# One-operand denominators, an earlier root table, and another order of the middle in a transformer block

### What is the reference?

```python
mod = (_silu(L0_c) @ L0_wmod).reshape(L0_c.shape[0], 6, 1, -1)
sa, ca, ga, sb, cb, gb = (mod[:, 0], mod[:, 1], mod[:, 2], mod[:, 3], mod[:, 4], mod[:, 5])
...
h = _layernorm(x, axis=-1) * (1 + ca) + sa
x = x + ga * _L0_attn_ref(h, L0_attn_w_qkv, L0_attn_b_qkv, L0_attn_w_o, L0_attn_b_o)
h = _layernorm(x, axis=-1) * (1 + cb) + sb
x = x + gb * _L0_ffn_ref(h, L0_ffn_W_gate, L0_ffn_W_up, L0_ffn_W_down)
```

### What was edited?

`denominators` of the first four units replaces one scalar_tensor_tensor on both columns by two tensor_scalar instructions, one for each column, whose second scalar is the sum's column. `root_table` (a square root on a constant, which makes ScalarE load that table) moves from ahead of the second norm to behind `exponents(11)` and `scale_probs(10)`. The order of calls in the middle changes on four engines; `modulate(27)` goes from ahead of `denominators(11)` to behind `normalise(0)`. The diff is cut to its core; the last hunk of TensorE's list, most of VectorE's and most of ScalarE's are shortened.

```diff
@@ GpSimd
             multiply_mod(4)
-            tail_diagonal(0)
             multiply_mod(5)
             multiply_mod(6)
+            tail_diagonal(0)
             multiply_mod(7)
@@ ScalarE
             scale_probs(10)
+            root_table()
+            scale_probs(11)
             sum_mod(9)
-            scale_probs(11)
-            weight_hi(16)
-            sum_mod(10)
             probs_hi(10)
             variance_root(0)
+            probs_hi(11)
+            sum_mod(10)
+            normalise_half(0)
             sum_mod(11)
-            probs_hi(11)
-            normalise_half(0)
+            group_hi(5)
             scale_ready()
-            group_hi(5)
...
             weight_hi(19)
-            root_table()
+            weight_hi(20)
             variance_root(1)
@@ VectorE, denominators
-                    V.scalar_tensor_tensor(out=den[:, u, :], in0=tail_e[:, u, :], scalar=float(TAIL_KEYS), in1=sums[:, u, :],
-                                           op0=ALU.mult, op1=ALU.add)
+                    for i in range(2):
+                        V.tensor_scalar(den[:, u, i:i + 1], tail_e[:, u, i:i + 1], float(TAIL_KEYS), sums[:, u, i:i + 1],
+                                        ALU.mult, ALU.add)
@@ VectorE
             denominators(0)
+            modulate(16)
+            denominators(1)
+            modulate(17)
             value_lo(0)
-            denominators(1)
-            modulate(16)
             mask_scores(2)
             mask_scores(3)
             row_max(2)
             row_max(3)
-            modulate(17)
+            denominators(2)
+            probs_lo(0)
             modulate(18)
-            denominators(2)
+            modulate(19)
             denominators(3)
...
+            denominators(10)
+            group_lo(4)
             residual_scale(0, 0)
-            denominators(10)
-            modulate(27)
+            probs_lo(8)
+            residual_add(0, 0)
             denominators(11)
-            residual_add(0, 0)
-            probs_lo(8)
+            probs_lo(9)
             residual_scale(0, 1)
-            probs_lo(9)
+            residual_stats(0, 0)
             residual_add(0, 1)
-            residual_stats(0, 0)
             residual_stats(0, 1)
             norm_by_root(0)
             normalise(0)
+            modulate(27)
             probs_lo(10)
-            group_lo(4)
             probs_lo(11)
@@ TensorE
             values(0, 1)
+            values(0, 2)
             scores(0)
-            values(0, 2)
...
             output_products(0, 1, 0)
             output_products(0, 1, 1)
+            group_values(5)
             probs_transpose(10)
-            group_values(5)
             probs_transpose(11)
```

More of the change, by code:

```diff
@@ L557, in _ @@
             query_hi(0)
+            key_hi(0)
+            key_hi(1)
             query_hi(1)
-            key_hi(0)
             query_hi(2)
             query_hi(3)
-            key_hi(1)
             weight_hi(11)
@@ L565, in _ @@
             key_hi(3)
+            silu_to_psum()
             exponents(0)
@@ L568, in _ @@
             exponents(1)
-            silu_to_psum()
             sum_mod(0)
+            sum_mod(1)
             scale_probs(0)
-            sum_mod(1)
             scale_probs(1)
             sum_mod(2)
+            exponents(2)
             probs_hi(0)
-            exponents(2)
+            value_hi(1)
             exponents(3)
+            scale_probs(2)
             sum_mod(3)
-            value_hi(1)
+            sum_mod(4)
+            scale_probs(3)
+            value_hi(2)
             probs_hi(1)
-            scale_probs(2)
-            scale_probs(3)
-            sum_mod(4)
+            sum_mod(5)
             exponents(4)
-            probs_hi(2)
-            sum_mod(5)
-            value_hi(2)
             sum_mod(6)
+            exponents(5)
             sum_mod(7)
             weight_hi(12)
-            exponents(5)
             value_hi(3)
             weight_hi(13)
+            probs_hi(2)
             probs_hi(3)
             scale_probs(4)
-            scale_probs(5)
             tail_sum()
             weight_hi(14)
+            scale_probs(5)
             exponents(6)
+            group_hi(0)
             exponents(7)
             probs_hi(4)
-            group_hi(0)
+            group_hi(1)
+            weight_hi(15)
+            probs_hi(5)
             scale_probs(6)
-            group_hi(1)
-            probs_hi(5)
+            group_hi(2)
             scale_probs(7)
-            group_hi(2)
+            gate_row_evac(ga_row, 0, 0, GA_BANKS[0])
             exponents(8)
-            gate_row_evac(ga_row, 0, 0, GA_BANKS[0])
             gate_row_evac(ga_row, 1, 1, GA_BANKS[1])
+            exponents(9)
             probs_hi(6)
-            exponents(9)
+            sum_mod(8)
             group_hi(3)
-            weight_hi(15)
             probs_hi(7)
@@ L617, in _ @@
             scale_probs(9)
-            sum_mod(8)
-            probs_hi(8)
             group_hi(4)
             exponents(10)
+            probs_hi(8)
+            weight_hi(16)
             probs_hi(9)
@@ L651, in _ @@
             mlp_input_hi(1, 3)
-            weight_hi(20)
             A(tail_e[:, 0, 0:1], tail_e[:, 0, 0:1], ACT.Silu)
@@ L923, in mlp_input_split @@
                                 ).then_inc(h2_upper, 1)
+            key_lo(0)
             query_lo(0)
             query_lo(1)
-            key_lo(0)
             query_lo(2)
+            key_lo(1)
             query_lo(3)
-            key_lo(1)
             key_lo(2)
+            key_lo(3)
             mask_scores(0)
@@ L935, in _ @@
             row_max(1)
-            key_lo(3)
             denominators(0)
+            modulate(16)
+            denominators(1)
+            modulate(17)
             value_lo(0)
-            denominators(1)
-            modulate(16)
             mask_scores(2)
@@ L944, in _ @@
             row_max(3)
-            modulate(17)
+            denominators(2)
+            probs_lo(0)
             modulate(18)
-            denominators(2)
+            modulate(19)
             denominators(3)
             mask_scores(4)
-            probs_lo(0)
             value_lo(1)
             row_max(4)
-            modulate(19)
             modulate(20)
+            mask_scores(5)
+            probs_lo(1)
+            row_max(5)
+            denominators(4)
             modulate(21)
-            probs_lo(1)
+            value_lo(2)
             modulate(22)
[L958 to L961, removed]
             modulate(23)
@@ L964, in _ @@
             denominators(5)
+            mask_scores(6)
+            mask_scores(7)
             probs_lo(2)
-            mask_scores(6)
+            row_max(6)
             probs_lo(3)
-            row_max(6)
-            mask_scores(7)
             row_max(7)
             modulate(24)
+            group_lo(0)
+            probs_lo(4)
             denominators(6)
+            group_lo(1)
             denominators(7)
-            probs_lo(4)
             mask_scores(8)
-            group_lo(0)
-            group_lo(1)
             row_max(8)
             probs_lo(5)
+            group_lo(2)
             mask_scores(9)
-            group_lo(2)
             row_max(9)
@@ L987, in _ @@
             denominators(9)
-            mask_scores(11)
             probs_lo(6)
             group_lo(3)
+            row_max(10)
+            mask_scores(11)
             probs_lo(7)
-            row_max(10)
             row_max(11)
+            denominators(10)
+            group_lo(4)
             residual_scale(0, 0)
-            denominators(10)
-            modulate(27)
+            probs_lo(8)
+            residual_add(0, 0)
             denominators(11)
-            residual_add(0, 0)
-            probs_lo(8)
+            probs_lo(9)
             residual_scale(0, 1)
-            probs_lo(9)
+            residual_stats(0, 0)
             residual_add(0, 1)
-            residual_stats(0, 0)
             residual_stats(0, 1)
@@ L1011, in _ @@
             mlp_input_scale(0)
+            mlp_input_lo(0, 0)
             mlp_input_split(0)
-            mlp_input_lo(0, 0)
             mlp_input_lo(0, 2)
@@ L1028, in _ @@
             mlp_input_lo(1, 0)
+            mlp_input_split(1)
             mlp_input_lo(1, 2)
-            mlp_input_split(1)
             weight_lo(20)
@@ L1289, in _ @@
             values(1, 1)
+            values(1, 2)
             scores(2)
-            values(1, 2)
+            values(1, 3)
             probs_transpose(0)
-            values(1, 3)
+            probs_transpose(1)
             values(2, 0)
-            probs_transpose(1)
             values(2, 1)
+            values(2, 2)
             scores(4)
-            values(2, 2)
             probs_transpose(2)
@@ L1302, in _ @@
             values(3, 1)
+            probs_transpose(3)
             values(3, 2)
-            probs_transpose(3)
             values(3, 3)
             scores(6)
+            attention_gate_row(0)
```

(11 more changed lines are left out.)

### What did one profiled run look like?

How to read it: one execution, slowest core, us unless ns; L and a number is a source line. 1 busy time by engine, 2 the same in 40 slices (tenths; PEclk the granted TensorE clock), 3 DMA queues, 4 the chain that set the end, 5 groups by cost and what they waited for, 6 DMA issues and landing times.

```text
span 333.5 us, 4585 instructions; the slowest of 8 cores (328.6 to 333.5 us)
## 1 busy us (share of the span) xinstructions
PE 307.0 (92%) x1638; PEld 257.5 (77%) x1638; DVE 245.2 (74%) x412; ACT 194.5 (58%) x347; POOL 60.6 (18%) x42
## 2 busy tenths in 40 slices
PE   6996999898699965999999999999999999999994
PEld 2775888676477755689888888888888888888883
DVE  3996897399988996877877777778656666666624
ACT  2873546698679978638755555555555555555420
POOL 0000000899566690200000000000000000000003
PEclk9999799999899987999999999999999999999999
DMA  7999999956999398213878687878864565500003
GB/s 191 293 340 325 331 326 316 345 184 196 259 295 329 124 302 322 82 69 113 276 237 255 242 271 255 252 260 247 268 200 141 185 196 182 193 0 0 2 0 126
DMA packets 20190, 71.10 MB, mean 213 GB/s; under 512 B 2628, under 2 KB 2628, under 8 KB 20168
## 3 DMA queue, kind: packets, MB, share of 16 engines
q1 hardware_dynamic: 19730, 70.79, 65.8%
q10 hardware_dynamic: 438, 0.02, 0.1%
HBM read 69.75 MB, written 1.05 MB: 212 GB/s over the span
## 4 chain that ended last, share of the span: by engine, by line
PE 69%; DVE 11%; DMA 6%; ACT 6%; issue 3%; SPq 2%; DVEq 2%; ACTq 0%
PE ps L1359 21%; PE ps L1363 11%; PE ps L1080 10%; PE ps L1081 10%; PE ps L1082 10%; DMA raw<-w_qk 6%; PE ps L1276 2%; SPq L296 2%; DVE raw L742 2%; DVE den L855 1%; DVEq L857 1%; ACT vt_h L551 1%; PE ps L1182 1%; PE ps L1278 1%; DVE ps L833 1%
## 5 line engine op out<-in xcount | busy, mean ns | idle before, releaser
L748 DVE TENSOR_TENSOR mlp_w<-raw,mlp_w 128x1024 fp32r<-128x1024 f32 x63 | 77.5, 1231 | 15.3 <-ACT mlp_w L397 15.2
L1359 PE MATMUL ps<-h,mlp_w 128*128 128x512 f32 x312 | 77.7, 391 | 0.3 <-ACT gb_row L544 0.3
L397 ACT CAST mlp_w<-raw 128x1024 fp32r<-128x1024 f32 x65 | 68.0, 1048 | 0.0
L1359 PEld LDWEIGHTS ps<-h,mlp_w 128*128 128x128 f32 x312 | 57.2, 188 | 11.8 <-ACT gb_row L544 0.7
L1363 PEld LDWEIGHTS ps<-h,mlp_w 128*128 128x128 f32 x312 | 42.6, 190 | 3.0
L1363 PE MATMUL ps<-h,mlp_w 128*128 128x256 f32 x312 | 43.5, 282 | 0.0
L375 POOL TENSOR_TENSOR y_sb<-y_sb,x_own 128x512 f32<-128x512 f32 x2 | 2.6, 1282 | 189.3 <-DVE y_sb L1070 189.3
L664 ACT COPY g_part<-ps 128x256 f32<-128x256 f32 x21 | 7.8, 373 | 49.6 <-PE ps L1363 49.1
L742 DVE SCALAR_TENSOR_TENSOR raw<-raw,s_row 128x1024 f32<-128x1024 f32 x28 | 35.5, 1291 | 0.0
L1080 PE MATMUL ps<-mlp_w,a_h 128*128 128x512 f32 x84 | 33.1, 394 | 0.0
L1081 PE MATMUL ps<-mlp_w,a_h 128*128 128x512 f32 x84 | 32.9, 392 | 0.0
(11 more groups left out here) (178 smaller groups left out, 593.4 us busy)
## 6 DMA issues: line engine op xcount, KB each, us to landing
raw<-w_mlp SPq DMA_DIRECT2D x65, 512.0 KB, 4.6
raw<-w_mod SPq DMA_DIRECT2D x48, 512.0 KB, 11.7
raw<-w_qk SPq DMA_DIRECT2D x8, 512.0 KB, 16.0
raw<-w_v SPq DMA_DIRECT2D x4, 512.0 KB, 13.4
raw<-w_o SPq DMA_DIRECT2D x4, 512.0 KB, 7.0
x_other<-x_in SPq DMA_DIRECT2D x2, 512.0 KB, 6.2
x_own<-x_in SPq DMA_DIRECT2D x2, 512.0 KB, 7.0
y_out<-y_sb SPq DMA_DIRECT2D x4, 256.0 KB, 2.2
```

What stands on the lines that cost most here:

```text
L397: COPY(split_of(n)[0], slot(("w", n))).then_inc(w_hi, 1)
L748: V.tensor_tensor(lo, slot(("w", n)), hi.bitcast(F32), ALU.subtract).then_inc(lo_dve, 1)
L1359: mm(ps[:, bank, :], wh[:, c], h2[:, k].rearrange("p s a t -> p (s a t)"), start=k == 0, stop=False)
```

### What were the times without the change?

| | us |
|---|---|
| time, median of 3 runs (lowest to highest) | 334.95 (334.53 to 335.04) |
| the profiled execution, its own time | 335.48 |
| its span, slowest core (the 8 cores) | 333.5 (328.6 to 333.5) |
| busy TensorE / VectorE / ScalarE / GpSimd | 307.0 / 245.2 / 194.5 / 60.6 |

### What did the forecast say?

TensorE works without gaps behind 162 us, so what counts is how much earlier the middle hands over. Three gains of 3.0, 2.0 and 1.3 us make 6.3, less 1.8: 4.5 us less, 330.4 us, range 327.4 to 333.2.

### What happened to the run time?

The kernel now needs 0.55% more time.

| | before | after |
|---|---|---|
| time, median of 5 executions each (lowest to highest), us | 334.95 (334.53 to 335.04) | 337.21 (336.03 to 337.69) |
| ratio, 95% interval | | 1.0055 (1.0043 to 1.0068) |
| the profiled execution's own time, us | 335.48 | 336.03 |
| its span, slowest core (the 8 cores), us | 333.5 (328.6 to 333.5) | 334.0 (328.5 to 334.0) |

The kernel became slower by 0.55%, about 1.8 to 2.3 us, where 4.5 us less was forecast. In this and all later comparisons of times, executions in which one die or both ran at a lower clock are left out.

What follows compares the result with a forecast made beforehand.

Steps and rivals of the forecast that it cites:

- The reordering itself I count as nothing: Middle of the kernel: the new order of calls was entered in the sum as no gain and no loss.
- The size of a hold: Two-column denominators: 0.14 us with GpSimd idle, 1.62 and 3.66 us while GpSimd multiplies two SBUF tiles.
- The removed denominators: TensorE's 3.3 us wait behind the 3.66 us denominator: a scalar column ends the hold by GpSimd, counted as 3.0 us.
- The root table: Between variance and root, in TensorE's 3.4 us wait: the 1.28 us load, moved earlier, falls into idle time.
- modulate(27) behind the norm: Ahead of the last denominator: 3.25 us against 1.2 us of its fellows; moved, it gives back 2.0 us at most.
- a nearly full ScalarE: Between 100 and 120 us ScalarE may swallow part of the first gain; part of the 1.8 us taken off.
- the returning modulation: modulate(27), now ahead of probs_lo(10) and the feed-forward input's modulation, costs its 1.2 us there; part of the 1.8 us.
- The way to the other side: VectorE's tighter list makes TensorE wait, modulate(27) delays feed-forward tiles: 6.3 us used up and 1.5 more, 336.5 us.
- slower: Whole kernel: the outcome of being slower by over 0.2%, given a chance of 0.06.

### Why was the prediction wrong?

**The main cause.** The change moved ScalarE's `weight_hi(15)` forward, from behind `group_hi(3)` to ahead of `probs_hi(5)` (the shortened diff doesn't show this). With that GpSimd's list lost its pause before `weight_lo(15)` (2.95 us before the change), and six of its instructions with two SBUF operands ran back to back. VectorE's `modulate(25)`, which also reads two SBUF operands, was issued into them, got no turn on seven of eight cores, and took 9.5 to 9.7 us in place of 1.21 us. On the slowest core, core 7, TensorE stood idle for 7.4 us behind it, and its granted clock was 0.65 in that stretch (110 to 120 us). With that one ScalarE call put back alone, the changed kernel took 328.23 and 329.07 us in place of 337.21, and both modulations took 1.20 to 1.22 us. With `modulate(25)` and `modulate(26)` moved back in VectorE's list instead, it took 330.89 us. With the ScalarE call moved forward alone in the kernel before, the time rose from 334.89 to 341.30 us, with a VectorE instruction of 9.64 to 9.67 us on every core. So that one call costs 6.4 us in the old order and 8 to 9 us in the new one, more than all that the rest of the change gains.

**The step that failed** was "The reordering itself I count as nothing": the new order of the calls stood in the sum at 0 us, without a reason, and it cost 8 to 9 us through one call. I had read from the trace that VectorE's two-operand instructions are held while GpSimd reads two SBUF operands, and used this only for the calls that the change takes away or moves. I didn't ask of the others, `modulate(24)` to `modulate(26)`, what GpSimd would be doing beside them in the new order. The change leaves GpSimd's calls in that stretch as they were and only moves a call of ScalarE that they wait for. The row that should have warned me was GpSimd's idle time of 2.95 us with ScalarE's `aw_h` as its releaser, at the very time when the two modulations ran at full speed.

**The size of a hold** was read too small as well. In the kernel before, a denominator took 3.66 us over a pair of GpSimd instructions, and `modulate(27)` took 3.25 us. From such rows a hold looks like one or two GpSimd instructions. The runs show no such bound: in the changed kernel it lasted through the rest of one and three more, to the end of GpSimd's run. The Trainium skill, SBUF — State Buffer, section "Summary: rules for kernel authors", says that where VectorE has two SBUF inputs and GpSimd's instruction reads SBUF, "the second one to issue **fully blocks** until the first finishes". The trace agrees that it blocks, but not on when it ends: the GpSimd instruction that was running finished 1.6 us after VectorE's was issued, and the hold went on for 7.0 us more.

**The removed denominators: right in mechanism, too small in size.** The first step was that a denominator of two SBUF operands is held by GpSimd, that one with a scalar column isn't, and that 3.0 us of TensorE's 3.3 us wait for `pt_l`, a remainder made by VectorE, would go. With this replacement alone in the old order the ratio was 0.9861 (0.9802 to 0.992), about 4.7 us, and each denominator took 0.2 us. The wait went. With it went a wait of 1.0 us for `tail_e`, and the granted clock between 80 and 100 us, 0.93 and 0.90 before on core 1, was 1.00. Which of these makes the difference is not shown, and the interval reaches down to 2.7 us.

The row behind the 3.0 us was that of the slowest core. On four of the eight cores of the kernel before TensorE waited only 1.0 us there. Even so the mean span of all cores fell by 4.2 us, from 331.1 to 326.9, so the gain isn't one of the slowest core alone.

**The root table: right.** The step was that its load of 1.28 us stands in TensorE's wait for the normalised rows and falls into idle time when it comes earlier. Forecast 1.3 us; moved alone it gave 0.9956 (0.9933 to 0.9978), about 1.5 us, and the wait for the normalised rows shrank from 4.1 or 4.2 us to 3.3.

**modulate(27) behind the norm: right in mechanism, probably too small.** The step was that it is held to 3.25 us ahead of the last denominator and takes 1.2 us behind the norm. Forecast were 2.0 us less there and 1.2 us that come back, 0.8 us in all. Moved alone it gave 0.9952 (0.9929 to 0.9975), about 1.6 us and at least 0.8. TensorE's wait for `pt_l` shrank by 2.1 us, and of the 1.2 us only 0.4 to 0.5 us came back at the norm.

**The sum.** The three parts measured alone make 4.7 + 1.5 + 1.6 = 7.8 us, net of what came back. The forecast had 6.3 us, less 1.8 us for a nearly full ScalarE and the returning modulation, so 4.5 us. The changed kernel without its stall, two executions, lies 5.8 to 6.7 us below the median of the kernel before, 334.89 us. So the forecast would have been cautious for the change without that one call. What takes 1.1 to 2.0 us from the sum of the parts there was not separated. The way to the other side that I named was a tighter VectorE list that makes TensorE wait for a remainder, for 336.5 us. The place was right (the wait is for `pt_l`), the reason another: VectorE's list was not too tight, it was held by GpSimd. That 336.5 us lies near the measured 337.21 is luck. I gave "slower" 0.06.

### What carries over to other kernels?

Where VectorE and GpSimd both work on SBUF with two operands, price a new order by what GpSimd does beside each such VectorE instruction, and not by VectorE's list alone. A pause in GpSimd's list can be what lets VectorE through; before moving a call that ends such a pause, look at what ran in it. An instruction with one tensor operand and a scalar column, or with its second operand in PSUM, was never held here (in the middle of every profiled kernel that has them, on all eight cores, two denominators took at most 0.34 us and a 128x1024 tile 1.22 us), and on a path that matters it is the safer form. Look at all cores before pricing a hold: in the kernel before, the same denominator took about 3.7 us on three of them and 1.4 us on five.

### What did the runs show of the hardware that was not expected?

A VectorE instruction with two SBUF operands that is held by GpSimd isn't always served at the next boundary of GpSimd's instructions, nor at any fixed one. In the changed kernel it let the running one and three more pass on seven cores (9.5 to 9.7 us in all) and only the running one on core 3 (2.52 us). The time of issue doesn't tell them apart: on core 3 it was issued 0.94 us after the running GpSimd instruction began, on six of the held cores 0.92 to 0.95 us after, and on core 7 0.72 us after. With GpSimd's pause closed in the old order it was held for 9.64 to 9.67 us on all eight cores, yet `modulate(27)` in the kernel before got through in the midst of three GpSimd multiplies in a row on all eight cores, after 3.24 to 3.36 us. What decides the turn stays open; no run was made for it.

In the changed kernel GpSimd runs six multiplies in a row from 67.41 to 81.59 us, and meanwhile VectorE's instructions with the row in PSUM take 1.20 to 1.22 us and its denominators with a scalar column 0.2 us each. The same form with its row in SBUF is the one that was held. So it is the second SBUF operand that exposes an instruction. The Trainium skill, GPSIMD Engine Reference, section "Specifications", names contention with VectorE instructions that have two SBUF inputs as one of two conditions; for this one the trace agrees.
